# GpSimd folds the squares of every int5 candidate, and VectorE places half of the candidates

## What was changed

GpSimd adds the upper 32 squares of each block of 64 to the lower 32, in place, for all 128 candidates, in four instructions for each candidate (two after each half is squared). VectorE waits for the fold and sums 32 values for each block in place of 64. The sum stands four steps behind the placing in place of three. VectorE places the eight odd candidates of all 8 jobs (64 in place of 8), ScalarE the other 64. The three merge tables have new run lengths. The number of buffers for the squares stays four.

```diff
--- before.py
+++ after.py
@@ -43,38 +43,41 @@
 
 ORDER = {
     "pe": [
-        0, 6, 4, 3, 2, 4, 3, 4, 4, 4, 3, 4, 4, 4, 3, 4, 4, 5, 5, 5, 2, 5, 8, 5, 6, 4, 4, 4, 4, 8, 2, 4, 2, 4, 1, 5, 2,
...
 FIRST_STEP, STEPS_PER_UNIT = 10, 25.0
 
-DVE_JOBS, DVE_PLACES = range(4, 8), (5, 11)
+DVE_JOBS, DVE_PLACES = range(0, 8), (1, 3, 5, 7, 9, 11, 13, 15)
+
+FOLDED, FOLD_PIECES = range(16), 4
 
...
-DIFFER_AT, SQUARE_AT, SUM_AT = 1, 2, 3
+DIFFER_AT, SQUARE_AT, SUM_AT = 1, 2, 4
...
+        q_folded = signal("q_folded")
...
+        class Fold(Step):
+
+
+
+            def __init__(self, c):
+                self.c = c
+                c.folded = q_folded.mark() if c.k in FOLDED else None
+
+            def pool(self, e):
+                c = self.c
+                if not c.folded:
+                    return
+                for half in range(2):
+                    e.wait_ge(*c.squared[half])
+                    n = FOLD_PIECES // 2
+                    for piece in range(half * n, (half + 1) * n):
+                        d = by_group(c.d[:, piece * JOBW // FOLD_PIECES:(piece + 1) * JOBW // FOLD_PIECES])
+                        low = d[:, :, 0:GROUP // 2]
+                        i = e.tensor_tensor(low, low, d[:, :, GROUP // 2:GROUP], ALU.add)
+                i.then_inc(q_folded.sem, 1)
+
         class Sum(Step):
             def __init__(self, c):
                 self.c = c
@@ -1704,8 +1729,13 @@
                 c = self.c
                 if c.k == 0 and c.job.errs_free:
                     e.wait_ge(*c.job.errs_free)
-                e.wait_ge(*c.squared[1])
-                e.tensor_reduce(c.job.errs[:, :, c.k], by_group(c.d), AX, ALU.add).then_inc(q_read.sem, 1)
+                d = by_group(c.d)
+                if c.folded:
+                    e.wait_ge(*c.folded)
+                    d = d[:, :, 0:GROUP // 2]
+                else:
+                    e.wait_ge(*c.squared[1])
+                e.tensor_reduce(c.job.errs[:, :, c.k], d, AX, ALU.add).then_inc(q_read.sem, 1)
 
         class Choose(Step):
...
                     quant.append(Sum(c))
                 c = get(s - SQUARE_AT)
                 if c:
-                    quant.append(Squared(c))
+                    quant.extend([Squared(c), Fold(c)])
                 turns = []
                 at = s - DIFFER_AT
                 if at % 16 == 0 and 2 <= at // 16 <= len(todo):
```

## The program it belongs to

```python
def mse_quant_dequant(w):
    wb = w.reshape(O, I // 64, 64)
    amax = jnp.max(jnp.abs(wb), axis=-1, keepdims=True)
    base = jnp.maximum(amax, 1e-08) / QMAX                 # QMAX = 15
    best_err = jnp.full(amax.shape, jnp.inf, dtype=w.dtype)
    best_scale = base
    for s in np.linspace(0.4, 1.0, 16):
        scale = base * jnp.asarray(s, dtype=w.dtype)
        deq = jnp.clip(jnp.round(wb / scale), -QMAX, QMAX) * scale
        err = jnp.sum((deq - wb) ** 2, axis=-1, keepdims=True)
        upd = err < best_err
        best_err = jnp.where(upd, err, best_err)
        best_scale = jnp.where(upd, scale, best_scale)
    deq = jnp.clip(jnp.round(wb / best_scale), -QMAX, QMAX) * best_scale
    return deq.reshape(O, I)

h = jnp.maximum(turbo_linear(x, w_fc), 0.0)                # turbo_linear(x, w) = x @ mse_quant_dequant(w).T
return turbo_linear(h * h, w_proj)
```

## Baseline

| what | before |
|---|---|
| median of three runs | 782.58 us (781.32 to 783.54) |
| the profiled execution's own time | 780.76 us |
| span of its slowest core | 778.8 us (cores 772.4 to 778.8) |
| granted TensorE clock, mean of a core | 0.951 to 0.962 |
| TensorE matmul busy | 639.4 us (82%) |
| VectorE busy | 641.0 us (82%) |
| ScalarE busy | 579.5 us (74%) |
| GpSimd busy | 28.2 us (4%) |
| chain that ended last, by engine | PE 46%, DVE 21%, ACT 18%, issue 9%, DMA 5% |

### One profiled run, no edit

The page is one execution under the profiler, slowest core; times in us unless marked ns, Lnnn a source line. Parts: engine busy times, 40 slices in busy tenths (PEclk is TensorE's granted clock), DMA queues, the critical chain, the costliest instruction groups (busy, mean ns, idle before and its releaser), DMA issues.

```text
span 778.8 us, 8752 instructions; the slowest of 8 cores (772.4 to 778.8 us)
## 1 busy us (share of the span) xinstructions
PE 639.4 (82%) x3168; PEld 293.5 (38%) x3168; DVE 641.0 (82%) x812; ACT 579.5 (74%) x589; POOL 28.2 (4%) x48
## 2 busy tenths in 40 slices
PE   3997998987577989999998777675359768998897
PEld 1433332422132344444434332221225554654343
DVE  4699999999999899978988999867739888967342
ACT  3999999899989989998997899789536446421010
POOL 3600000000000000000000000000000100000000
PEclk9999999998999999999999999899779969999999
DMA  5982131532030337446533300400596958559520
GB/s 125 316 289 78 53 110 55 216 109 87 12 109 5 108 93 227 170 152 215 185 110 135 109 1 0 163 0 0 126 266 175 246 130 194 160 172 313 202 81 9
DMA packets 29376, 103.31 MB, mean 133 GB/s; under 512 B 4070, under 2 KB 11030, under 8 KB 23958
## 3 DMA queue, kind: packets, MB, share of 16 engines
q1 hardware_dynamic: 19830, 77.59, 30.6%
q10 hardware_dynamic: 4992, 19.92, 7.8%
q0 software_dynamic: 4512, 5.24, 4.7%
HBM read 96.29 MB, written 11.70 MB: 139 GB/s over the span
## 4 chain that ended last, share of the span: by engine, by line
PE 46%; DVE 21%; ACT 18%; issue 9%; DMA 5%; ACTq 0%; DVEq 0%
ACT w_err L1689 11%; PE half L1664 8%; PE half L1671 8%; PE bank L1243 7%; DVE errs L1708 6%; PE bank L1374 6%; ACT w_int L1626 4%; PE bank L1067 4%; PE bank L623 3%; PE half L1661 2%; DMA w_err<-in_n_L_gu 2%; PE half L1243 2%; DMA w_nat<-in_n_L_pr 1%; DMA L_fc_store<-w_nat 1%; PE half L1776 1%
## 5 line engine op out<-in xcount | busy, mean ns | idle before, releaser
L1708 DVE TENSOR_REDUCE errs<-w_err 128x32 f32<-128x2048 f32 x128 | 288.5, 2281 | 39.4 <-ACT w_err L1689 38.5
L1689 ACT ACTIVATE w_err<-half 128x1024 f32<-128x1024 f32 x256 | 254.3, 1067 | 30.3 <-PE half L1671 24.7
L1626 ACT ACTIVATE w_int<-w_ratio 128x2048 uint8<-128x2048 f32 x120 | 234.7, 1957 | 3.5 <-DVE w_ratio L1584 3.5
L1664 PE MATMUL half<-w_int,w_err 128*128 128x512 fp8e4 x480 | 148.5, 392 | 57.3 <-ACT w_err L1689 57.2
L1671 PE MATMUL half<-w_int,w_err 128*128 128x512 fp8e4 x512 | 158.2, 392 | 0.0
L1664 PEld LDWEIGHTS half<-w_int,w_err 128*128 128x128 bf16 x480 | 37.1, 99 | 155.3 <-ACT w_err L1689 120.7
L1671 PEld LDWEIGHTS half<-w_int,w_err 128*128 128x128 bf16 x512 | 51.3, 100 | 69.6 <-issue 15.3
L1243 PE MATMUL bank<-slab,xT 128*80 128x352 f32 (+1 forms) x176 | 63.2, 491 | 11.6 <-issue 10.3
L623 PE MATMUL bank<-slab,xT 128*80 128x512 f32 (+4 forms) x128 | 48.7, 505 | 1.9 <-ACT xT L581 1.3
L1067 PE MATMUL bank<-slab,oT 128*80 128x512 f32 x88 | 42.7, 606 | 1.7 <-ACT oT L996 1.7
L1374 PE MATMUL bank<-slab,hidT 128*80 128x512 f32 (+1 forms) x86 | 40.8, 593 | 0.0
(11 more groups left out here) (283 smaller groups left out, 849.4 us busy)
## 6 DMA issues: line engine op xcount, KB each, us to landing
slab<-in_moe_d SPq DMA_DIRECT2D x8, 768.0 KB, 5.5
slab<-in_moe_g SPq DMA_DIRECT2D x8, 704.0 KB, 4.7
slab<-in_moe_u SPq DMA_DIRECT2D x8, 704.0 KB, 5.0
slab<-in_L0a_wq SPq DMA_DIRECT2D x4, 1024.0 KB, 16.9
slab<-in_L0a_wo SPq DMA_DIRECT2D x4, 1024.0 KB, 8.1
slab<-in_L0f_wq SPq DMA_DIRECT2D x4, 1024.0 KB, 4.7
slab<-in_L0f_wo SPq DMA_DIRECT2D x4, 1024.0 KB, 5.4
L_pr_store<-w_nat ACTq DMA_DIRECT2D x4, 1024.0 KB, 6.1
```

The lines of the kernel that those rows point to most:

```text
L1626: e.activation(c.r, c.job.v, ACT.Relu, bias=QMAX, scale=-1.0 / c.n).then_inc(q_placed.sem, 1)
L1664: e.matmul(bank, take, c.before.r[:, part].bitcast(F8), start=False, stop=True, skip_group_check=True)
L1689: e.activation(c.d[:, half * HALF:(half + 1) * HALF], halves[half][:, :], ACT.Square, bias=-c.lacks * c.n).then_inc(q_sq.sem, 1)
L1708: e.tensor_reduce(c.job.errs[:, :, c.k], by_group(c.d), AX, ALU.add).then_inc(q_read.sem, 1)
```

## Forecast, written ahead of the run

The prediction took TensorE to bound the candidate stage: 456 us, some compressible, and 25 us of hand-over waits give about 482 us, 78 less than before. So 782.6 - 78 = 705 us, in a range of 670 to 755.

## Measured

Slower: a run takes 1.5% more time than it did.

The changed kernel takes 794.14 us (median) against 782.23 us before: a ratio of 1.0152, with a 95% interval of 1.0122 to 1.0182. One of its five runs, of 813.03 us, was in a slower state of the chip with a lower granted TensorE clock on one die; the other four took 791.87 to 797.14 us. The forecast was 705 us.

What follows compares the result with a forecast made beforehand.

Steps and rivals of the forecast that it cites:

- What paced the stage before: First 560 us, candidates beside the forward thread: ScalarE, busy 507 us, paces; VectorE close behind with 497, TensorE 456.
- What the change takes from ScalarE (110 us): Candidate stage: ScalarE loses 56 placings of 1.957 us, 110 us, and falls to about 397 us.
- from the sums (146 us): VectorE's sums in the candidate stage read half as many values; at half of 2.281 us each they lose 146 us.
- adds in placings (68 us): VectorE in the candidate stage gains 56 placings of 1.216 us, 68 us, which leaves it about 419 us.
- TensorE would be the next limit: Candidate stage: TensorE keeps its 456 us, part of it waiting matmuls, and becomes the limit at or somewhat under that.
- 2.1 to 4.2 us: GpSimd's cost for one candidate's four adds of 256 values; all candidates 270 to 540 us.
- the sum of 482 us: Candidate stage after the change: TensorE at 456 us, some compressible, and 25 us of waits; 78 us less than before.
- a way to the other side: Fold over 4.3 us a candidate, GpSimd pacing the stage at some 570 us: about 792 us; chance of slower 0.09.
- 25 us for waits at the hand-overs: Candidate stage: waits added to TensorE's 456 us; before, the stretch was 53 us longer than its busiest engine.
- The 219 us behind the stage: The stretch after the first 560 us keeps its work.
- the prediction's estimate: GpSimd's fold, from the skill's 4,497 ns for 2048 values: 2.2 us a candidate, about 290 us, off the limit.

## Afterwards

### Why the prediction was wrong

The main cause: folding on GpSimd costs so much, in its own time and in mutual hold-ups with VectorE, that the two together pace the candidate stage, in which each weight block's 16 scales are tried. The fold (four adds of 256 squares for each of the 128 candidates) kept GpSimd busy for 467 us of the 529 us from the first add to the last, and it holds 29% of the chain of work that ended last, in pieces of up to 68 adds in a row. With two of the four adds left out and all else of the change in place the kernel takes 736.75 us, 57 us less than with all four (794.14) and 6% less than before. The other two adds turn a gain of some 46 us into a loss of 12.

Point by point:

- What paced the stage before: ScalarE, then VectorE. Borne out as far as the runs go. With the new order and neither part of the new division of work the kernel took 799.34 us. With the 56 placings (the rounding of a candidate to bytes) moved to VectorE and no fold, VectorE was busy for 702 us, held half of the chain, and the kernel took 815.93 us; with the fold and the placings left on ScalarE it took 812.95. Both together with half of the adds took 736.75. Each half of the change needs the other; which of the two engines came first the runs do not show.
- What the change takes from ScalarE (110 us), from the sums (146 us) and adds in placings (68 us). Nearly right: the placings on ScalarE fell by 112 us, though its whole busy time fell by 92 only; the sums fell by 135 us; the placings on VectorE rose to 90 us where 64 of 1.216 us make 78, the rest being hold-ups.
- That TensorE would be the next limit, with GpSimd off it. This is the step that failed. The prediction put a candidate on GpSimd at 2.1 to 4.2 us, up to 540 us in all, and then left GpSimd out of the sum of 482 us. The adds took 467 us, 3.6 us a candidate, and with 62 us of idle 529 us from the first to the last; the stage is not shorter than that. Undisturbed adds followed one another every 0.68 us, so all 512 would take 349 us. The fold began late, too: GpSimd's own preparations kept it from the first add until 35.5 us, 13.5 us after the first square had begun.
- The missing term is the mutual hold-up. Placings on VectorE and adds on GpSimd held each other up: two adds beside a placing took 2.62 us in place of 1.40, and a placing among unbroken adds took 8.05 us in place of 1.22. It lengthened the adds by some 115 us in all (a mean of 949 ns against a median of 725). With 8 placings in place of 64 the mean was 834 ns, so about half of the lengthening goes with the very placings that the change moves to VectorE. The prediction named this only as a way to the other side. Its time there, 792 us, came within 2 us of the measured one; its condition, over 4.3 us a candidate, was not needed, as 3.6 us of adds and 0.5 us of idle for each candidate did it, behind a start at 35.5 us that it did not count. That the two sums meet so closely is in part luck.
- 25 us for waits at the hand-overs, over 456 us of TensorE. Too little as well: with half of the adds the last dequantisation began at 515 us, where 482 us was forecast for the whole stage. The stage stayed well over its busiest engine, TensorE with 442 of the first 500 us. What makes up the difference no run tests; the in-order streams and the single difference in PSUM are likely reasons.
- The 219 us behind the stage keep their work. Right: the last dequantisation starts 12.9 us later and the span is 13.0 us longer.

The new run lengths are not the cause. On the old division of work they and the later sum cost 17 us (799.34 us), but the changed division with the old order and the earlier sum took 828.56 us, 34 us more than with the new. Whether a third order would hide more of the adds was not tried.

The Trainium skill, GPSIMD Engine Reference, section 3.1, gives 4,497 ns for an add of 2048 values, from which the prediction's estimate was 2.2 us a candidate and 290 us in all. The trace agrees on the rate (0.549 us for 256 more values, 4.4 us for 2048) and shows a fixed 0.176 us, paid in each of the four pieces: 0.725 us each at the median, 349 us for all of them when undisturbed. The Trainium skill, SBUF — State Buffer, section "SBUF: two separate sides", says that VectorE's operations in a two-port mode (working through the shared pair of ports beside its own) or with two SBUF inputs and GpSimd's operations hold that shared pair exclusively for the whole instruction. The trace agrees on who is held: the placings and the two-input operations grew beside the adds (a write of the dequantisation from 2.293 to 2.696 us at the median), and the one-input sums did not (1.202 to 1.223 us over all 128). The page gives the pair to the instruction that starts first; here a placing was once held by some ten adds of 256 values in a row. With adds of 512 values, 17 of them without a gap, no placing took over 2.373 us, longer by 1.15 us and so by less than one add.

What stays open: how the 57 us divide between GpSimd's own time and the hold-ups. Cutting the adds' busy time by 56 us with two long adds in place of four short ones left the kernel at 794.47 us, with 23 us more busy time on VectorE. So the two can't be priced apart from these runs; no run takes the hold-ups away and leaves the adds. No run has more than the four buffers for the squares either, though ScalarE stood 27 us for a sum to free one. The granted TensorE clock of the first 560 us was 0.94 against 0.97; with the placings moved and no fold it was 0.93, so the adds are not needed for it, and what it costs was not measured. Nor is it settled why the fold alone, which relieves VectorE and takes nothing from ScalarE, makes the kernel 14 us slower with the same order. Three operations on VectorE are candidates: in that run a forward operation of 0.69 us took 7.18 us, and two small ones of 0.18 us at the start of a job took 7.42 and 4.70, 18 us too long in all, each among unbroken adds of 256 values.

### What to carry to other kernels

Before work goes to an idle engine, put its whole cost per unit beside the pace that the others are to reach, with the fixed part of each piece; a bound that reaches past that pace belongs in the sum. When GpSimd takes elementwise work, count its time and VectorE's two-port and two-input operations as one shared resource, and count what each such operation that the same change moves to VectorE adds to it. Here the moved placings went with about half of the lengthening of the adds and paid all the same: without them the kernel took 812.95 us against 794.14. An average busy share does not show this: cutting GpSimd's busy time by 56 us with longer pieces gave nothing, while VectorE was busy for 23 us more. And when a new task is put behind an engine's preparations, look at when it can begin: here 13.5 us after its first input began to be written.

### What the runs showed of the hardware

- An add of two fp32 operands from SBUF on GpSimd takes 0.725 us for 256 values per partition and 1.274 us for 512, at the median; unbroken adds of 256 followed one another every 0.68 us.
- A placing (fp32 to uint8, 2048 values) on VectorE that met unbroken adds of 256 values on GpSimd was held for 7 us, some ten adds, and not for one only; with the fold alone three other operations were held for 4.5 to 7.2 us in the same way. Without adds the longest of 64 placings took 1.228 us. With adds of 512 values, 17 of them unbroken, the longest placing took 2.373 us: it got in after less than one add.
- The clamp of the dequantisation was held for less than one add: with adds of 0.725 us it (int16, 2048 values, one input) took 1.102 us at the median against 0.694, and with adds of 1.274 us 1.642 us.
- A one-input fp32 sum on VectorE was untouched by the adds: 1.202 to 1.223 us over 128 of them.
